# Gated linear attention's output product with the values as weights and the scores moving

## The chip, the cores and the metric

The kernel runs on one core of a Trainium2 chip. The metric is the device time of one execution in microseconds, as the median of several runs. TensorE multiplies matrices (a weight load, then a matmul that moves columns through the array), VectorE (DVE) and ScalarE (ACT) work on tiles, GpSimd (POOL) does small work here, SyncE issues transfers. Each engine has its own queue, which it works through in order; engines meet only at semaphores.

## The reference, cut to what matters

The reference is one block: gated linear attention, a mixture of experts with attention, an attention with position bias, and the mixture again, on an input of 16 batch elements x 256 tokens x 128 channels in fp32. The part in question is the first one. For each batch element it has 4 heads with 16 key channels, 32 value channels and 64 memory slots, and runs two recurrences over the tokens:

```
hk = hk * g + k (x) s      ok = q . hk          (first recurrence)
qv = softmax(ok)
hv = hv * g + s (x) v      ov = qv . hv         (second recurrence)
o  = ov * rsqrt(mean(ov*ov) + eps) * gnorm_w * silu(gate),   x = x + o @ Wo
```

The kernel writes each recurrence as masked products. The second becomes, per head, a score matrix B of 256 x 256 with the part above the diagonal masked off, and ov = B times the values (256 tokens x 32 channels). This last product is what is changed.

## The kernel before, in words

The stage works on one batch element (256 tokens, two blocks of 128) at a time, in 17 steps: `step(b, c, r)` does the second half of element b and the first half of element c = b + 1 together, so that the two interleave on each engine. The first step has no second half and the last one no first half; steps 0 to 15 below are counted by b. The loop body holds two steps. The order on each engine is written out by hand in that engine's `step`.

TensorE's step is: `read_keys` (b) with its transposes (lines 465 and 477 to 479), `turn_x` and `project` (c, lines 487, 495, 500), `turn_p` (b), `sums` (c), `read_values` of heads 0 and 1 (b, lines 458 and 459), `rotate` (c, line 520), `read_values` of heads 2 and 3, `turn_v` (c, line 525), `out` (b, lines 542 to 544), the key scores `keys` of the four heads (c, lines 458 and 459 again, with 32 rows where `read_values` has 64), `project_out` (b, lines 559 and 563). The helper `causal_pair` makes each head's scores of one matmul of 256 columns and one of 128, as the block above the diagonal is not computed; the 384 columns of a head lie side by side in `g_B`. Each fp32 matmul of these is two instructions in the trace, a transpose is one.

VectorE masks each head's scores out of PSUM into `g_B` (line 335), two heads after the first `read_values`, and two after the rotation of the keys. Then follow `squares` (the copy of the product out of PSUM into `g_o` at line 342, the squares in `g_sq`, their sums), two key masks of c (line 327), the `gate` (lines 350, 353, 357) which needs GpSimd's inverse root (line 417), two more key masks, the reciprocals and the residual.

ScalarE copies the transposed values into `g_vs` (line 449) and later the transposed gated result into `g_oT` (line 452).

In `out` the scores are the weights (128 x 128) and the values move, 32 columns at a time; the result lies with the tokens on the partitions, so that VectorE can use it at once. Each head waits for its own mask:

```
for h in range(GH):
    pe.wait_ge(G["Bm"].sem, G["Bm"].at(b, h + 1))
```

Of the kernel before, what the change touches and what calls it, by code (L numbers as in the profile page):

```python
# [14 lines left out]
P = 128  # L15
D = 128
B, T = 16, 256
NT = B * T // P
TB = T // P
# [3 lines left out]
GH, GM, GK, GV, KS = 4, 64, 16, 32, 4  # L23
PAD = KS - 1
CAUSAL = T + P
# [41 lines left out]
def build(nc, io):  # L67
    with ExitStack() as ctx:
        def sb(name, shape, dt=F32):
            return ctx.enter_context(nc.sbuf_tensor(name, shape, dt))  # L70
# [5 lines left out]
        def sig(name, per):  # L76
            signals.append(Signal(ctx.enter_context(nc.semaphore(name)), per))
            return signals[-1]
# [4 lines left out]
        ident, identb = sb("ident", [P, P]), sb("identb", [P, P], BF16)  # L83
# [18 lines left out]
        g_A, g_B = sb("g_A", [P, GH * CAUSAL]), sb("g_B", [P, GH * CAUSAL])  # L102
# [3 lines left out]
        g_v, g_o, g_sq, g_oT = (sb(n, [P, T]) for n in ("g_v", "g_o", "g_sq", "g_oT"))  # L106
# [54 lines left out]
        g_vs, g_sgs = [g_v[:], room[3][:, 0:T]], [g_sg[:], room[3][:, T:2 * T]]  # L161

        ps = [ctx.enter_context(nc.psum_tensor(f"ps{i}", [P, 512], F32)) for i in range(8)]
# [31 lines left out]
        G = {n: sig("g_" + n, p) for n, p in dict(  # L195
            st=2, mv=2, ve=1, rstd=1, xn=2, xT=1, xnT=1, qk=1, v=1, sg=1, eqkv=2, qkv=2, eg=2,
            sgt=2, rotd=1, qc=1, rs=1, qkr=1, clip=2, E=1, A=GH, Am=GH, Z=1, rz=1, ok=1, okz=1, mx=1, okm=1, ek=1,
            sm=1, smr=1, qv=1, pv=1, tE=1, tP=1, tv=1, ET=1, pT=1, vt=1, Bt=GH, Bm=GH, o=1, oc=1, sq=1, ss=1, sv=1,
            orstd=1, o1=1, o2=1, o3=1, oT=1, oTs=1, y=1, x=1).items()}


# [45 lines left out]
        def gla_steps(eng, step):  # L247

            step(None, 0, 1)
            with eng.Fori(0, B // 2 - 1) as i:  # L250
                for r in range(2):
                    step(i * 2 + r, i * 2 + (r + 1), r)
            step(B - 2, B - 1, 0)
            step(B - 1, None, 1)

        def gla_vector(dve):
# [81 lines left out]
            vh = lambda tile_: tile_.rearrange("p (a c) -> p a c", c=GV)  # L338

            def squares(b):  # L340
                dve.wait_ge(G["o"].sem, G["o"].at(b, 1))
                nc.vector.tensor_copy(g_o[:], ps[6][:, 0:T]).then_inc(G["oc"].sem, 1)
                dve.wait_ge(G["oc"].sem, G["oc"].at(b, 1))
                nc.vector.tensor_tensor(g_sq[:], g_o[:], g_o[:], ALU.mult).then_inc(G["sq"].sem, 1)
                dve.wait_ge(G["sq"].sem, G["sq"].at(b, 1))
                nc.vector.tensor_reduce(g_ss[:], vh(g_sq[:]), AXX, ALU.add).then_inc(G["ss"].sem, 1)  # L346
# [17 lines left out]
            def step(b, c, r):  # L364
# [21 lines left out]
                if second:  # L386
                    squares(b)
# [33 lines left out]
        def gla_scalar(act):  # L421
            def step(b, c, r):
                q, second, first = 1 - r, b is not None, c is not None
                if second:
                    act.wait_ge(G["tE"].sem, G["tE"].at(b, 1))
                    nc.scalar.copy(g_ET[:], ps[5][:]).then_inc(G["ET"].sem, 1)
                if first:
                    act.wait_ge(G["xT"].sem, G["xT"].at(c, 1))
                    nc.scalar.copy(g_xnT[:, PAD:], ps[3][:, 0:T]).then_inc(G["xnT"].sem, 1)
                if second:  # L430
                    act.wait_ge(G["okm"].sem, G["okm"].at(b, 1))
                    nc.scalar.activation(g_ek[:], g_ok[:], ACT.Exp).then_inc(G["ek"].sem, 1)
                if first:
                    act.wait_ge(G["sg"].sem, G["sg"].at(c, 1))
                    act.wait_ge(G["sgt"].sem, G["sgt"].at(c, 0))
                    for t in range(TB):
                        nc.scalar.activation(g_eg[:, t * D:(t + 1) * D], ps[1 + t][:, T:T + D], ACT.Tanh, scale=0.5).then_inc(G["eg"].sem, 1)
                    act.wait_ge(G["qk"].sem, G["qk"].at(c, 1))
                    nc.scalar.activation(g_e[:, 0:2 * T], ps[0][:], ACT.Tanh, scale=0.5).then_inc(G["eqkv"].sem, 1)
                    act.wait_ge(G["v"].sem, G["v"].at(c, 1))  # L440
                    nc.scalar.activation(g_e[:, 2 * T:], ps[3][:, T:2 * T], ACT.Tanh, scale=0.5).then_inc(G["eqkv"].sem, 1)
                    act.wait_ge(G["clip"].sem, G["clip"].at(c, TB))
                    nc.scalar.activation(g_Es[q], g_sc[:], ACT.Exp).then_inc(G["E"].sem, 1)
                if second:
                    act.wait_ge(G["tP"].sem, G["tP"].at(b, 1))
                    nc.scalar.copy(g_pT[:], ps[7][:]).then_inc(G["pT"].sem, 1)
                if first:
                    act.wait_ge(G["tv"].sem, G["tv"].at(c, 1))
                    nc.scalar.copy(g_vs[q], ps[3][:, 0:T]).then_inc(G["vt"].sem, 1)
                if second:  # L450
                    act.wait_ge(G["oT"].sem, G["oT"].at(b, 1))
                    nc.scalar.copy(g_oT[:], ps[7][:, 0:T]).then_inc(G["oTs"].sem, 1)

            gla_steps(act, step)

        def gla_tensor(pe):
            def causal_pair(out, lhs, rhs):
                nc.tensor.matmul(out[:, 0:T], lhs[:, 0:P], rhs, start=True, stop=True)
                return nc.tensor.matmul(out[:, T:CAUSAL], lhs[:, P:T], rhs[:, P:T], start=True, stop=True)
# [23 lines left out]
            def turn_x(c):  # L483
                pe.wait_ge(G["xn"].sem, G["xn"].at(c, TB))
                pe.wait_ge(G["vt"].sem, G["vt"].at(c, 0))
                for t in range(TB):
                    ins = nc.tensor.transpose(ps[3][:, t * P:(t + 1) * P], g_xn[:, t * P:(t + 1) * P], ident[:])
                ins.then_inc(G["xT"].sem, 1)
# [16 lines left out]
            def turn_p(b):  # L505
                pe.wait_ge(G["pv"].sem, G["pv"].at(b, 1))
                pe.wait_ge(G["x"].sem, G["x"].at(b, 0))
                turn(ps[7], g_pv).then_inc(G["tP"].sem, 1)
# [9 lines left out]
            def rotate(c):  # L518
                pe.wait_ge(G["qkv"].sem, G["qkv"].at(c, 1))
                nc.tensor.matmul(ps[1][:], rot[:], g_qkv[:, 0:2 * T], start=True, stop=True).then_inc(G["rotd"].sem, 1)  # L520
# [15 lines left out]

            def out(b, r):
                pe.wait_ge(G["vt"].sem, G["vt"].at(b, 1))
                for h in range(GH):
                    pe.wait_ge(G["Bm"].sem, G["Bm"].at(b, h + 1))  # L540
                    a, v = h * CAUSAL, h * GV
                    nc.tensor.matmul(ps[6][:, v:v + GV], g_B[:, a:a + P], g_vs[r][:, v:v + GV], start=True, stop=True)
                    nc.tensor.matmul(ps[6][:, P + v:P + v + GV], g_B[:, a + P:a + T], g_vs[r][:, v:v + GV], start=True, stop=False)
                    ins = nc.tensor.matmul(ps[6][:, P + v:P + v + GV], g_B[:, a + T:a + CAUSAL], g_vs[r][:, P + v:P + v + GV],
                                           start=False, stop=True)
                ins.then_inc(G["o"].sem, 1)

            def keys(c, h):
                if not h:
                    pe.wait_ge(G["qkr"].sem, G["qkr"].at(c, 1))  # L550
                if h >= 2:
                    pe.wait_ge(G["Am"].sem, G["Am"].at(c, h - 1))
                rows = slice(32 * h, 32 * h + 32)
                causal_pair(ps[h % 2], g_qk[rows, T:2 * T], g_qk[rows, 0:T]).then_inc(G["A"].sem, 1)
# [12 lines left out]
            def step(b, c, r):  # L567
                q, second, first = 1 - r, b is not None, c is not None
                if second:
                    read_keys(b, r)  # L570
                if first:
                    turn_x(c)
                    project(c)
                if second:
                    turn_p(b)
                if first:
                    sums(c, q)
                if second:
                    read_values(b, range(2))
                if first:  # L580
                    rotate(c)
                if second:
                    read_values(b, range(2, GH))
                if first:
                    turn_v(c)
                if second:
                    out(b, r)
                if first:
                    for h in range(GH):
                        keys(c, h)  # L590
                if second:
                    project_out(b)
# [1224 lines left out]
```

## Time and profile before

| what | value |
|---|---|
| median of 3 runs | 2023.9 us (2012.5 to 2026.64) |
| the profiled execution's own time | 2014.74 us |
| its span, first to last instruction | 2012.9 us |
| mean granted clock of TensorE over the span | 0.822 |
| TensorE busy, share of the span | 1601.7 us, 80% |
| VectorE busy | 1125.5 us, 56% |
| ScalarE busy | 719.1 us, 36% |

The span is that of one profiled execution, and all durations of rows come from it. A timeline row merges instructions of one line that follow one another: its first number is the start of the first, the second the time until the end of the last, and xN is how many there are. The idle time of the engine before the row, and what ended it, stand in brackets. PE is TensorE's matmul and PEld its weight load. A granted clock of 1.00 is 2.4 GHz, 0.50 is 1.2 GHz.

### The profile page before, as it was taken

The page shows a single profiled execution, that of the slowest core. Times are in us where ns is not written, and L with a number is a line of the kernel's source. Part 1 is how long each engine was busy: PE and PEld are TensorE (multiplying, and loading weights), DVE is VectorE, ACT ScalarE, POOL GpSimd, SP SyncE. Part 2 cuts the span into 40 slices and gives each one's busy share as a digit, 9 for nine tenths or more (in the row PEclk, how much of TensorE's full clock was granted, in tenths as well). Part 3 has the DMA queues.
Part 4 walks back from the last instruction along what each step waited for, and adds up shares of the span by engine and source line. Part 5 has one row for each costly group of instructions (what it writes and reads, how often), then busy time and mean ns, then how long its engine had stood idle before and what let it go on. Part 6 is the DMA issues. An engine that isn't in the chain of part 4 may idle for free.

```text
span 2012.9 us, 39617 instructions
## 1 busy us (share of the span) xinstructions
PE 1601.7 (80%) x11828; PEld 1000.5 (50%) x11829; DVE 1125.5 (56%) x3020; ACT 719.1 (36%) x1476; POOL 579.1 (29%) x1059
## 2 busy tenths in 40 slices
PE   3889889898626888887497799999945887888498
PEld 2677767777512444444375244444422444444276
DVE  2665665666426877773243465565425777775243
ACT  0111111111003655564242044454512565565143
POOL 1010000100032455542243222222022454553234
PEclk9767677676667998897698599999966898898599
DMA  6000000000041333430223333333122333331122
GB/s 187 1 0 0 0 0 0 0 0 0 0 104 44 87 87 90 90 81 18 65 79 103 79 81 82 79 81 73 27 63 59 81 92 86 84 91 39 48 79 58
DMA packets 125168, 116.66 MB, mean 58 GB/s; under 512 B 17255, under 2 KB 107885, under 8 KB 125028
## 3 DMA queue, kind: packets, MB, share of 16 engines
q1 hardware_dynamic: 119396, 102.34, 22.2%
q0 software_dynamic: 5632, 12.63, 1.8%
q8 instruction: 66, 1.08, 0.2%
q14 instruction: 74, 0.61, 0.1%
HBM read 61.13 MB, written 53.65 MB: 57 GB/s over the span
## 4 chain that ended last, share of the span: by engine, by line
PE 64%; DVE 14%; issue 8%; POOL 6%; SPq 3%; ACT 3%; DMA 1%; DVEq 0%; POOLq 0%; ACTq 0%
PE ps L1174 5%; PE ps L500 5%; PE ps L1221 5%; PE ps L1486 4%; PE ps L1500 3%; PE ps L1225 3%; PE ps L1179 3%; PE ps L1240 2%; PE ps L495 2%; PE ps L1186 2%; DVE a_nm L703 2%; PE ps L1147 2%; DVE g_e L703 2%; PE ps L1491 2%; PE ps L1181 2%
## 5 line engine op out<-in xcount | busy, mean ns | idle before, releaser
L1068 ACT ACTIVATE a_P<-ps 128x512 f32<-128x512 f32 (+1 forms) x384 | 215.3, 565 | 257.3 <-PE ps L1195 249.6
L703 DVE TENSOR_REDUCE a_nm<-ps 128x2 f32<-128x512 f32 x256 | 167.9, 682 | 68.5 <-PE ps L1186 65.1
L707 DVE TENSOR_REDUCE g_e<-ps 128x3 f32<-128x384 f32 x256 | 139.2, 555 | 110.6 <-PE ps L1186 104.0
L703 DVE TENSOR_REDUCE g_e<-ps 128x2 f32<-128x512 f32 x256 | 168.6, 681 | 55.6 <-PE ps L1186 54.0
L1179 PE MATMUL ps<-a_ks,a_qs 54*128 54x256 bf16 x384 | 107.9, 304 | 99.1 <-DVE a_nm L703 61.2
L1190 PE MATMUL ps<-a_qs,a_ks 57*128 57x256 bf16 x576 | 162.8, 290 | 2.5 <-ACT a_P L1068 1.2
L1186 PE MATMUL ps<-a_ks,a_qs 54*128 54x256 bf16 x576 | 160.6, 300 | 0.0
L1195 PE MATMUL ps<-a_qs,a_ks 57*128 57x256 bf16 (+1 forms) x576 | 148.9, 265 | 0.0
L1179 PEld LDWEIGHTS ps<-a_ks,a_qs 54*128 54x128 bf16 x384 | 35.4, 95 | 184.9 <-DVE a_nm L703 94.8
L890 POOL TENSOR_SCALAR a_ve<-a_mv 128x2 f32<-128x2 f32 x112 | 24.7, 220 | 347.0 <-DVE a_mv L650 346.9
L414 POOL TENSOR_SCALAR g_sv<-g_ss 128x8 f32<-128x8 f32 x16 | 3.2, 198 | 351.6 <-DVE g_ss L346 351.6
L879 POOL DMA_INDIRECT row_sorted<-a_row,a_pr x64 | 65.6, 1025 | 126.0 <-DVE a_pr L635 116.2
L500 PE MATMUL ps<-g_xnT,g_wc 128*128 128x256 f32 x384 | 97.8, 416 | 0.0
L1174 PE MATMUL ps<-later_k,identb 128*128 128x384 bf16 x256 | 90.1, 354 | 8.9 <-DVE g_e L707 8.5
L1068 ACT ACTIVATE g_rt<-ps 128x512 f32<-128x512 f32 (+1 forms) x96 | 53.9, 562 | 117.1 <-PE ps L1195 117.0
L500 PEld LDWEIGHTS ps<-g_xnT,g_wc 128*128 128x128 f32 x384 | 84.0, 219 | 22.4 <-issue 9.7
L1486 PE MATMUL ps<-m_w,g_o 128*128 x160 | 87.9, 632 | 1.7 <-issue 1.0
L893 POOL TENSOR_TENSOR a_rs<-a_ve,neg_half 128x2 f32<-128x2 f32 x112 | 82.4, 735 | 21.0 <-POOL a_ve L890 21.0
L1174 PE MATMUL ps<-later_q,identb 128*128 128x384 bf16 x256 | 84.3, 329 | 1.7 <-ACT a_P L1068 0.6
L1532 ACT ACTIVATE g_o<-ps,a_colsf 128x128 f32<-128x128 f32 x80 | 36.6, 458 | 115.0 <-PE ps L1478 114.8
L1073 ACT COPY g_A<-ps 128x512 f32<-128x512 f32 x96 | 55.9, 583 | 47.8 <-PE ps L1225 47.6
L1563 DVE COPY g_ek<-ps 128x512 f32<-128x512 f32 x40 | 27.7, 691 | 76.9 <-PE ps L1491 73.8
(306 smaller groups left out, 4714.2 us busy)
## 6 DMA issues: line engine op xcount, KB each, us to landing
qk_parts<-a_pt SPq DMA_DIRECT2D x192, 96.0 KB, 2.3
qk_parts<-a_pt SPq DMA_DIRECT2D x288, 64.0 KB, 2.1
a_qs<-qk_parts SPq DMA_DIRECT2D x72, 192.0 KB, 3.7
a_ks<-qk_parts SPq DMA_DIRECT2D x72, 192.0 KB, 4.3
g_A<-row_sorted SPq DMA_DIRECT2D x40, 128.5 KB
g_B<-row_sorted SPq DMA_DIRECT2D x40, 128.5 KB, 2.1
g_wc<-qk_parts SPq DMA_DIRECT2D x24, 192.0 KB, 4.0
g_cw<-qk_parts SPq DMA_DIRECT2D x24, 192.0 KB, 4.4
```

What stands on the lines that cost most here:

```text
L500: ins = nc.tensor.matmul(out, g_wc[:, (n * KS + s) * P:(n * KS + s + 1) * P], g_xnT[:, s:s + T], start=(s == 0), stop=(s == KS - 1))
L703: nc.vector.tensor_reduce(a_nms[r % 2].rearrange("p (t h) -> p t h", t=TB)[:, :, slot(h)], ps[h % 2][:].rearrange("p (t c) -> p t c", t=TB ...
L707: nc.vector.tensor_reduce(a_m3s[r % 2][:, 3 * slot(h):3 * slot(h) + 3], ps[h % 2][:, 0:CAUSAL].rearrange("p (t c) -> p t c", c=P), AXX, AL ...
L893: nc.gpsimd.tensor_tensor(a_rs[li][:], a_ve[li][:], neg_half[:, 0:TB], ALU.pow).then_inc(S[f"rstd{li}"].sem, 1)
L1068: nc.scalar.activation(a_P[h % NP][:, 0:W], ps[2 + h % 2][:, 0:W], ACT.Exp).then_inc(S["PT"].sem, 1)
L1174: nc.tensor.matmul(out[:, 0:CAUSAL], identb[:], later[:], start=True, stop=False)
L1179: nc.tensor.matmul(out[:, 0:T], q[:, 0:P], kk, start=True, stop=True)
L1186: nc.tensor.matmul(out[:, cols], q[:, P:T], kk, start=ffn, stop=True).then_inc(S["S"].sem, 1)
L1190: nc.tensor.matmul(out[:, 0:T], kk[:, 0:P], q, start=ffn, stop=ffn)
L1195: nc.tensor.matmul(out[:, last[0]], kk[:, P:T], last[1], start=ffn, stop=True).then_inc(S["ST"].sem, 1)
L1221: nc.tensor.matmul(bank[col:col + VA, c:c + T], va[:, 0, h, :], a_P[h % NP][:, 0:T], start=True, stop=not ffn)
L1486: nc.tensor.matmul(ps[r][:], m_zT[r], m_w1[:, bass.ds(e * HID, HID)], start=True, stop=True).then_inc(M["h"].sem, 1)
```

## The change: what it does

The values become the weights, 128 tokens x 32 channels per head, and the masked scores move: 256 columns from the first token block, and 128 from the second, added onto the columns of the later tokens. The four heads write partitions 0 to 31, 32 to 63, 64 to 95 and 96 to 127 of one PSUM bank, so the result lies with the channels on the partitions. `out` waits for all four masks ahead of its first matmul. ScalarE copies the result into `g_sq`, which is not in use at that time, and TensorE transposes it back in two blocks (`turn_out`), which stands in the queue between the key scores of heads 1 and 2. VectorE's copy of line 342 then reads the transposed result from the other half of the bank. The semaphore `o` now counts to three in an element: product, copy, transposes.

```diff
--- before.py
+++ after.py
@@ -195,7 +195,7 @@
         G = {n: sig("g_" + n, p) for n, p in dict(
             st=2, mv=2, ve=1, rstd=1, xn=2, xT=1, xnT=1, qk=1, v=1, sg=1, eqkv=2, qkv=2, eg=2,
             sgt=2, rotd=1, qc=1, rs=1, qkr=1, clip=2, E=1, A=GH, Am=GH, Z=1, rz=1, ok=1, okz=1, mx=1, okm=1, ek=1,
-            sm=1, smr=1, qv=1, pv=1, tE=1, tP=1, tv=1, ET=1, pT=1, vt=1, Bt=GH, Bm=GH, o=1, oc=1, sq=1, ss=1, sv=1,
+            sm=1, smr=1, qv=1, pv=1, tE=1, tP=1, tv=1, ET=1, pT=1, vt=1, Bt=GH, Bm=GH, o=3, oc=1, sq=1, ss=1, sv=1,
             orstd=1, o1=1, o2=1, o3=1, oT=1, oTs=1, y=1, x=1).items()}
 
 
@@ -338,8 +338,8 @@
             vh = lambda tile_: tile_.rearrange("p (a c) -> p a c", c=GV)
 
             def squares(b):
-                dve.wait_ge(G["o"].sem, G["o"].at(b, 1))
-                nc.vector.tensor_copy(g_o[:], ps[6][:, 0:T]).then_inc(G["oc"].sem, 1)
+                dve.wait_ge(G["o"].sem, G["o"].at(b, 3))
+                nc.vector.tensor_copy(g_o[:], ps[6][:, T:2 * T]).then_inc(G["oc"].sem, 1)
                 dve.wait_ge(G["oc"].sem, G["oc"].at(b, 1))
                 nc.vector.tensor_tensor(g_sq[:], g_o[:], g_o[:], ALU.mult).then_inc(G["sq"].sem, 1)
                 dve.wait_ge(G["sq"].sem, G["sq"].at(b, 1))
@@ -448,6 +448,8 @@
                     act.wait_ge(G["tv"].sem, G["tv"].at(c, 1))
                     nc.scalar.copy(g_vs[q], ps[3][:, 0:T]).then_inc(G["vt"].sem, 1)
                 if second:
+                    act.wait_ge(G["o"].sem, G["o"].at(b, 1))
+                    nc.scalar.copy(g_sq[:], ps[6][:, 0:T]).then_inc(G["o"].sem, 1)
                     act.wait_ge(G["oT"].sem, G["oT"].at(b, 1))
                     nc.scalar.copy(g_oT[:], ps[7][:, 0:T]).then_inc(G["oTs"].sem, 1)
 
@@ -536,13 +538,20 @@
 
             def out(b, r):
                 pe.wait_ge(G["vt"].sem, G["vt"].at(b, 1))
+                pe.wait_ge(G["Bm"].sem, G["Bm"].at(b, GH))
                 for h in range(GH):
-                    pe.wait_ge(G["Bm"].sem, G["Bm"].at(b, h + 1))
                     a, v = h * CAUSAL, h * GV
-                    nc.tensor.matmul(ps[6][:, v:v + GV], g_B[:, a:a + P], g_vs[r][:, v:v + GV], start=True, stop=True)
-                    nc.tensor.matmul(ps[6][:, P + v:P + v + GV], g_B[:, a + P:a + T], g_vs[r][:, v:v + GV], start=True, stop=False)
-                    ins = nc.tensor.matmul(ps[6][:, P + v:P + v + GV], g_B[:, a + T:a + CAUSAL], g_vs[r][:, P + v:P + v + GV],
-                                           start=False, stop=True)
+                    nc.tensor.matmul(ps[6][v:v + GV, 0:T], g_vs[r][:, v:v + GV], g_B[:, a:a + T], start=True, stop=True)
+                for h in range(GH):
+                    a, v = h * CAUSAL, h * GV
+                    ins = nc.tensor.matmul(ps[6][v:v + GV, P:T], g_vs[r][:, P + v:P + v + GV], g_B[:, a + T:a + CAUSAL],
+                                           start=False, stop=True, skip_group_check=True)
+                ins.then_inc(G["o"].sem, 1)
+
+            def turn_out(b):
+                pe.wait_ge(G["o"].sem, G["o"].at(b, 2))
+                for t in range(TB):
+                    ins = nc.tensor.transpose(ps[6][:, T + t * P:T + (t + 1) * P], g_sq[:, t * P:(t + 1) * P], ident[:])
                 ins.then_inc(G["o"].sem, 1)
 
             def keys(c, h):
@@ -586,7 +595,12 @@
                 if second:
                     out(b, r)
                 if first:
-                    for h in range(GH):
+                    for h in range(2):
+                        keys(c, h)
+                if second:
+                    turn_out(b)
+                if first:
+                    for h in range(2, GH):
                         keys(c, h)
                 if second:
                     project_out(b)
```

## Rows read from the trace of the kernel before

**Rows 1.** Page, parts 1 and 4: busy time of the engines; chain by engine.

```profile
PE 1601.7 (80%) x11828; PEld 1000.5 (50%) x11829; DVE 1125.5 (56%) x3020; ACT 719.1 (36%) x1476; POOL 579.1 (29%) x1059
...
PE 64%; DVE 14%; issue 8%; POOL 6%; SPq 3%; ACT 3%; DMA 1%; DVEq 0%; POOLq 0%; ACTq 0%
```

**Rows 2.** Chain of waits, step 8: start us, us, what.

```profile
324.11 0.44 DVE g_o L342
...
328.71 0.43 DVE g_o L357
...
329.19 0.70 PE ps L559 x2
```

**Rows 3.** Timeline, step 8: start us, us, engine line operation, count, idle time before.

```profile
318.16 0.71 PE L458 MATMUL ps<-g_pT,g_ET 64*128 64x256 f32 x4
...
318.69 0.39 PE L459 MATMUL ps<-g_pT,g_ET 64*128 64x128 f32 x4
...
321.04 0.44 PE L525 MATMUL ps<-ident,g_qkv 128*128 128x128 f32 x2
...
321.31 0.31 PE L542 MATMUL ps<-g_v,g_B 128*128 128x32 f32 x2
...
321.51 0.37 ACT L449 COPY a_ks<-ps 128x256 f32<-128x256 f32 x1 [4.48 <-PE ps L525]
...
321.77 1.01 DVE L335 TENSOR_TENSOR g_B<-ps,tri 128x384 f32<-128x384 f32 x2
...
323.69 0.39 PE L544 MATMUL ps<-g_v,g_B 128*128 128x32 f32 x2
...
324.00 1.06 PE L458 MATMUL ps<-g_qk 32*128 32x256 f32 x4
...
324.83 0.66 PE L459 MATMUL ps<-g_qk 32*128 32x128 f32 x4
```

**Rows 4.** Timeline, step 2.

```profile
132.64 1.02 DVE L335 TENSOR_TENSOR g_B<-ps,tri 128x384 f32<-128x384 f32 x2
...
134.87 0.71 PE L458 MATMUL ps<-g_qk 32*128 32x256 f32 x4
134.98 0.42 DVE L342 COPY g_o<-ps 128x256 f32<-128x256 f32 x1 [1.32 <-PE ps L544]
...
135.41 0.39 PE L459 MATMUL ps<-g_qk 32*128 32x128 f32 x4
```

**Rows 5.** Busy time by stretch; the value before DMA share is the granted clock.

```profile
122.90:136.40 13.50, 12.25 (x79) 9.84 (x77) 7.08 (x15) 2.35 (x5) 0.00 (x0) 1.00 0.00 0
...
310.70:324.10 13.40, 12.75 (x79) 10.40 (x77) 8.28 (x17) 2.38 (x6) 0.00 (x0) 1.00 0.00 0
324.30:344.60 20.30, 17.59 (x64) 14.03 (x63) 13.68 (x28) 2.41 (x6) 2.77 (x4) 0.50 0.00 0
```

**Rows 6.** Chain of waits, step 8: the convolution projections.

```profile
310.16 5.47 PE ps L500 x24
```

**Rows 7.** Timeline, last step.

```profile
537.47 1.59 PE L458 MATMUL ps<-g_pT,g_ET 64*128 64x256 f32 x4 [0.70 <-DVE g_B L335]
...
538.46 1.03 PE L459 MATMUL ps<-g_pT,g_ET 64*128 64x128 f32 x4
539.12 1.02 DVE L335 TENSOR_TENSOR g_B<-ps,tri 128x384 f32<-128x384 f32 x2 [1.34 <-PE ps L459]
...
544.78 0.42 DVE L342 COPY g_o<-ps 128x256 f32<-128x256 f32 x1 [4.64 <-PE ps L544]
```

**Rows 8.** Timeline of VectorE, three other steps.

```profile
419.70 0.42 DVE L342 COPY g_o<-ps 128x256 f32<-128x256 f32 x1 [1.33 <-PE ps L544]
...
450.62 0.42 DVE L342 COPY g_o<-ps 128x256 f32<-128x256 f32 x1 [1.32 <-PE ps L544]
...
514.71 0.42 DVE L342 COPY g_o<-ps 128x256 f32<-128x256 f32 x1 [1.32 <-PE ps L544]
```

**Rows 9.** Line 342: what its engine sat idle for, us, times.

```profile
  PE ps L544: 24.5, 16
```

## The prediction

> **What bounds the kernel now.** First the shares: TensorE is busy for 80% of the span and holds 64% of the chain that ended last, VectorE 14% [rows 1]. That says where the time is, not what this edit is worth, since the edit touches one stage, the gated linear attention, whose 16th and last output product ends just before 544.78 us [rows 7]. So I read the chain of waits inside one of its steps [rows 2]: once the output product's last matmuls (line 544) are done, VectorE's copy of the product (342) starts at 324.11, then come squares, GpSimd's power and the three gate operations (the last is 357), and 5.08 us after that copy TensorE's transposes of the gated result (559) at 329.19, on which the rest of the step hangs. In between TensorE computes the next element's key scores and waits. Whatever makes the copy of line 342 start later therefore moves the step's end by as much; what only makes TensorE less busy between 324 and 329 gains nothing. The number that decides is the distance from the end of the masks (335) to that copy.
>
> The order of time in the same step [rows 3] shows what it is now. The last two masks run from 321.77 to 322.78. The output product starts at 321.31, before them: its loop waits head by head, so heads 0 and 1 are computed under the masks of heads 2 and 3. It is 24 short matmuls, the last end at 324.08, and the copy starts 1.33 us after the last mask (1.32 in step 2, 133.66 to 134.98 [rows 4]). The clock matters beside this: TensorE is granted 1.00 (2.4 GHz) from the projections to about the output product and 0.50 (1.2 GHz) from there to the next projections [rows 5]; in step 8 it has fallen just after 324.1, 1.4 us behind the masks' end, in step 2 only after 136.4, at least 2.7 us behind it.
>
> **The change, part by part.**
>
> Removed: 24 matmuls, and the head start under the masks. The new product waits for all four masks before its first matmul. At full clock the old one needed 2.8 us of TensorE, but only 1.3 us of it lay behind the masks: this 1.3 us is all that can be won in a step, and the rest of the saving is time in which TensorE now stands idle.
>
> Added on the same path, at full clock, counted from the end of the masks:
>
> (a) the wait itself: 0.06 us, from the gate's end (328.71 + 0.43) to line 559's start at 329.19 [rows 2].
>
> (b) the product. Each head is one matmul of 256 moving columns and one of 128, each of two passes, 16 instructions. No row shows a split of the array by columns. From below, if four heads run entirely side by side with no switching: 2 x 0.228 + 2 x 0.11 = 0.68 us, 0.228 us being a 256-column fp32 pass (24 in 5.47 us, line 500 [rows 6]) and 0.11 its half. From above, if each waits for the one before: 8 x 0.228 + 8 x 0.11 = 2.7 us. The nearest row is the value scores, whose two heads lie in two row halves of the array, with the same 256 and 128 columns: from the first matmul at 318.16 to the last end at 319.08 it is 0.92 us for both heads [rows 3], where one after the other would be 1.35 us; the next matmul can start some 0.06 us before that end. I take 0.86 us until TensorE is free and 0.92 us until the data is there.
>
> (c) ScalarE's new copy, 256 columns out of PSUM: line 449 has this shape, 0.37 us, with 0.04 us before it (321.48 to 321.51); 0.41 us. ScalarE is free then, and behind the new wait it has only the copy of line 452, which needs the gate anyway.
>
> (d) the key scores of heads 0 and 1, now between product and transposes in TensorE's queue: 134.87 to 135.80 in step 2 at full clock [rows 4], 324.00 to 325.49 in step 8, where the clock fell [rows 3]. They cover (c); so the transposes start at 0.06 + 0.86 + 0.86 = 1.78 us at full clock.
>
> (e) the two transposes: line 525 has 0.44 us at full clock, line 559 0.69 us at the low one. Then 0.04 us to the copy.
>
> The copy at full clock is thus at 1.78 + 0.44 + 0.04 = 2.26 us, 0.94 us later than now. With the clock falling at 1.4 us, as in step 8, the keys have run about 0.5 us of their 0.86 and the remaining 0.36 takes 0.72, then the slow transposes: 2.14 + 0.69 + 0.04 = 2.87, 1.55 us later. With keys and transposes all slow: 0.92 + 1.43 + 0.69 + 0.04 = 3.08, 1.75 us later. I take the mean of the two steps seen, 1.25 us, with 0.75 (the lower end of b) and 1.75 as ends.
>
> Costs nothing: keys of heads 2 and 3 behind the new wait (they need a mask that VectorE does only after the squares, as now); VectorE's two key masks, 1.0 us under GpSimd's part, which moves with the rest; the copy of line 342, same size. No DMA and nothing on the queues of SyncE or GpSimd moves.
>
> The last step has no next element, hence no keys, and there the change gains: at the low clock the old product trails the masks by 4.64 us (540.14 to 544.78 [rows 7]). The new: 0.06, then 2.02 us by the value scores in that step (537.47 to 539.49), 0.41, 0.05, 0.69, 0.04: 3.27 us, 1.37 us earlier.
>
> **Sum.** 15 steps x 1.25 = 18.7, less 1.4: +17 us. Against the profiled execution (2014.74 us, span 2012.9) that is 2032; its time lies 9 us under the median of the runs shown, 2023.9, so I name 2041. The ends 0.75 and 1.75 give +10 and +25. A second unknown widens this: the steps differ by themselves, according to when the clock rises in them. The copies of line 342 at 419.70 and 450.62 lie 30.92 us apart, while the three steps from 419.70 to 514.71 average 31.67 [rows 8]. Later copies shift all following risings; I allow 0.5 us a step, 7 us, either way. The likeliest case's own range is +3 to +32: 2027 to 2056.
>
> **Rivals.**
>
> Program order inside the product. The trace shows row halves progressing freely: four matmuls of line 458, two per head, start before the first of line 459 [rows 3], though in the code head 0's line 459 stands ahead of head 1's. For column groups that is open. If they kept order, head h+1's first pass could start only beside head h's second: five slots for each set instead of two, 5 x 0.228 + 5 x 0.11 = 1.69 us, 1.0 us more at full clock, up to 2.0 where it has fallen; at 1.5, 15 x 2.75 - 1.4 + 2.0 = +42, 2066. The Trainium skill, "TensorE: Matmul & The Clock Gate", section "What overlaps and what doesn't", states that matmuls start and end strictly in program order, which would bring this about; this case's rows of line 458 speak against it for rows, and no run yet shows columns.
>
> No packing: the change doesn't do what it says, the four heads run one after another. Product 2.7 us at full clock, 2.0 over (b), mostly at the low clock, 3 us: 15 x 4.25, and 2.6 net in the last step, +66, 2090. Against it: the row halves did run side by side.
>
> Clock falls earlier. TensorE now idles some 1.3 us before the product (321.48 to 322.84) and does less; if it is taken down before the product in all steps, 0.06 + 1.85 + 1.49 + 0.69 + 0.04 - 1.32 = 2.8 us a step, +41, 2065. For it: the clock already falls in this neighbourhood. Against: product and keys follow at once.
>
> Not slower, by the clock's rise. If the shifted steps all have the rise as early as the shortest step shown, each gains 31.67 - 30.92 = 0.75 us, and where the clock also holds through the transposes the delay is 0.94: 15 x 0.19 - 1.4 = +1.5, 2025. It decides once the mean step shrinks by as much as the delay. For it: steps of 30.92 us do occur; against: long steps stand among them, and the new delay has no reason to hold the good phase.
>
> **Chances.** Forecast 0.57; program order 0.15; no packing 0.10; early fall 0.06; not slower 0.12. Faster by over 1% needs more than the last rival gives and is a tail of it, 0.03. Within 1% (20 us, about what a measurement of this kernel can tell from no change): the rest of that rival, 0.09, and rather more than half of the forecast, 0.32, in all 0.41. Slower: 0.25 + 0.15 + 0.10 + 0.06 = 0.56. The range 2020 to 2068 takes in the forecast's own, most of the last rival and of the two at 2065; no packing and tails, under 0.2, lie outside.
>
> **What would show it.** The copy of line 342 should start some 1.9 to 3.1 us after the last mask instead of 1.32, and 3.3 instead of 4.64 in the last step. The new matmuls' first starts of the four heads should lie close together; spaced by 0.23 us or more they show order or no packing. The idle time of VectorE before the copy, 24.5 us now in 16 steps [rows 9], should grow by about 17. The granted clock around the product shows whether it fell early. I would be wrong first in (b), and next in how the clock's steps meet the longer steps.

## The result and the profile after

The changed kernel takes 2039.07 us (median of 17 runs, 2032.7 to 2054.57) against 2030.04 us for the kernel before in the same comparison (17 runs, 2012.5 to 2037.55). The ratio is 1.0065, with a 95% interval from 1.0046 to 1.0085: by the ratio slower by about 13 us (the two medians lie 9 us apart), clear of zero and within 1%. The profiled execution has a span of 2030.8 us, 17.9 more than that of before; both are single executions, and their times lie 6 and 15 us under these medians.

TensorE does less and the kernel takes longer. These are the lines of the page that answer to [rows 1]:

```profile
PE 1583.8 (78%) x11732; PEld 969.7 (48%) x11733; DVE 1124.9 (55%) x3020; ACT 724.2 (36%) x1492; POOL 578.2 (28%) x1059
...
PE 63%; DVE 17%; issue 8%; POOL 5%; SPq 3%; ACT 3%; DMA 1%; DVEq 0%; POOLq 0%; ACTq 0%
```

TensorE is busy for 17.9 us less and has 96 matmuls fewer; ScalarE has 16 copies more. In the chain VectorE's share rose from 14% to 17%: the masks, which used to lie beside TensorE's work, have become part of the chain. The chain of waits (start us, us, what) shows it. In step 8 of the kernel before it comes to VectorE's copy through TensorE alone, from the rotation to the old product, past the masks:

```profile
319.09 1.05 PE ps L520 x2
...
321.11 0.37 PE ps L525 x2
321.47 0.14 PE ps L542 x2
...
323.63 0.22 PE ps L543 x2
323.85 0.24 PE ps L544 x2
```

In step 7 of the changed kernel it goes through the masks (line 544 is now the first set of the new product, 547 the second, 460 and 461 the keys, 554 the transposes back):

```profile
300.74 1.03 DVE g_B L335 x2
301.77 0.14 issue
301.90 0.64 PE ps L544 x8
302.54 0.22 PE ps L547 x8
302.76 0.64 PE ps L460 x4
303.40 0.22 PE ps L461 x4
303.62 0.38 PE ps L554 x2
304.00 0.02 issue
304.03 0.44 DVE g_o L342
```

From the last mask's end (301.77) to VectorE's copy (304.03) it is 2.26 us, where it was 1.32 [rows 4]; the whole way is now in line. ScalarE's copy is not in the chain, the keys cover it. The same stretch in the order of time gives the new operations (start, us, engine line operation, count, idle time before):

```profile
301.90 0.64 PE L544 MATMUL ps<-g_B,a_ks 128*32 128x256 f32 x8 [1.47 <-DVE g_B L335]
...
302.33 0.43 PE L547 MATMUL ps<-g_B,a_ks 128*32 128x128 f32 x8
...
302.69 0.71 PE L460 MATMUL ps<-g_qk 32*128 32x256 f32 x4
...
302.82 0.37 ACT L452 COPY g_sq<-ps 128x256 f32<-128x256 f32 x1 [1.97 <-PE ps L547]
...
303.55 0.44 PE L554 MATMUL ps<-ident,g_sq 128*128 128x128 f32 x2
304.03 0.42 DVE L342 COPY g_o<-ps 128x256 f32<-128x256 f32 x1 [2.27 <-PE ps L554]
```

Sixteen passes end 0.86 us after the first starts. One after the other, 8 passes of 256 columns alone would take 1.8 us by [rows 6]: the four column groups run side by side. In the chains, two old passes of 32 moving columns take 0.22 us (line 543), and so do all eight new ones of 128 (line 547). TensorE stands idle for 1.47 us before the product, as it waits for all masks.

Step 3 shows a step in which the clock fell early, and below it the last step, which has no keys:

```profile
168.41 1.02 DVE L335 TENSOR_TENSOR g_B<-ps,tri 128x384 f32<-128x384 f32 x2
...
171.01 0.65 PE L461 MATMUL ps<-g_qk 32*128 32x128 f32 x4
171.59 0.69 PE L554 MATMUL ps<-ident,g_sq 128*128 128x128 f32 x2
172.31 0.42 DVE L342 COPY g_o<-ps 128x256 f32<-128x256 f32 x1 [2.89 <-PE ps L554]
...
560.10 0.68 PE L547 MATMUL ps<-g_B,a_ks 128*32 128x128 f32 x8
...
561.99 0.42 DVE L342 COPY g_o<-ps 128x256 f32<-128x256 f32 x1 [2.87 <-PE ps L554]
```

The distance is 2.89 us in step 3, with the later keys and the transposes at half speed, and 2.87 in the last step, where it was 4.64 [rows 7]. Over all 16 steps VectorE's idle time before the copy, the answer to [rows 9], is

```profile
  PE ps L554: 39.9, 16
```

so 15.4 us more than the 24.5 of before: 17.2 more in the 15 steps with keys, 1.8 less in the last.

### The profile page after: what moved, and what is told of

Its sections match the earlier page's. It is cut to its first block, busy times and chain, and to the rows that moved or that the text cites. A ratio compares the mean times of both kernels' runs of the same rounds, so it can differ in the third digit from the quotient of the medians.

```text
span 2030.8 us, 39483 instructions
## 1 busy us (share of the span) xinstructions
PE 1583.8 (78%) x11732; PEld 969.7 (48%) x11733; DVE 1124.9 (55%) x3020; ACT 724.2 (36%) x1492; POOL 578.2 (28%) x1059
## 4 chain that ended last, share of the span: by engine, by line
PE 63%; DVE 17%; issue 8%; POOL 5%; SPq 3%; ACT 3%; DMA 1%; DVEq 0%; POOLq 0%; ACTq 0%
PE ps L1188 5%; PE ps L1235 5%; PE ps L502 5%; PE ps L1500 4%; PE ps L1514 3%; PE ps L1239 3%; PE ps L1193 3%; PE ps L1254 3%; DVE a_nm L717 2%; PE ps L497 2%; PE ps L1200 2%; PE ps L1161 2%; DVE g_e L717 2%; PE ps L1268 2%; PE ps L1505 2%
## 5 line engine op out<-in xcount | busy, mean ns | idle before, releaser
L1235 PE MATMUL ps<-g_sc,a_va 128*32 128x256 f32 x192 | 69.6, 449 | 0.6 <-ACT g_pv L1082 0.6
```

What stands on the lines that cost most here:

```text
L1235: nc.tensor.matmul(bank[col:col + VA, c:c + T], va[:, 0, h, :], a_P[h % NP][:, 0:T], start=True, stop=not ffn)
```

## The experiments

Each run is read in two ways. The distance from the end of the last mask to the copy of line 342 comes from the profiled execution and repeats to 0.01 us at a given clock. The time is a median with an interval, and single executions of one kernel spread over 25 us and more; a part of that lies outside the stage: from its end to the end of the span the profiled executions differ between 1455 and 1478 us, though no edit touches that part. All ratios are to the kernel before.

**Is it the wait for all masks, or the way back?** Theory: both lie in one line; the product takes as long behind the last mask as one head does, and copy, keys and transposes come after it. Three runs take one piece each.

head_waits, each head's own wait in place of the common one:

```
-    pe.wait_ge(G["Bm"].sem, G["Bm"].at(b, GH))
     for h in range(GH):
+        pe.wait_ge(G["Bm"].sem, G["Bm"].at(b, h + 1))
         a, v = h * CAUSAL, h * GV
...
```

> The changed kernel, but each head's first matmul waits only for its own mask again. Theory (the four heads run side by side, so the product takes as long after the last mask as one head does): the distance from the last mask's end to the copy of line 342 stays at 2.27 us in steps with full clock, at most 0.1 less, and the time is that of the changed kernel within 0.2%. Rival (waiting for all four masks is what costs the time, since the head start is lost): the distance falls by about 1 us a step and the time by some 15 us, back to that of the kernel before.

Measured: 2037.74 us, ratio 1.0068 (1.0027 to 1.0110), the time of the changed kernel. The distance in step 7 (timeline), and the idle time before the copy in all 16 steps (us, times):

```profile
300.48 0.42 DVE L342 COPY g_o<-ps 128x256 f32<-128x256 f32 x1 [2.16 <-PE ps L554]
```

```profile
  PE ps L554: 34.7, 16
```

In a step at full clock it is 0.11 us less, as the theory has it, and not 1 us less; the rival falls. What the theory did not foresee: all 15 steps have 2.16, none 2.8 or 2.9, because the clock no longer falls in this stretch (the last section). That ends the stage 7.4 us earlier in the profiled execution (562.4 against 569.8), which the medians don't show.

old_all_masks, the kernel before with the common wait:

```
     pe.wait_ge(G["vt"].sem, G["vt"].at(b, 1))
+    pe.wait_ge(G["Bm"].sem, G["Bm"].at(b, GH))
     for h in range(GH):
-        pe.wait_ge(G["Bm"].sem, G["Bm"].at(b, h + 1))
...
```

> The kernel before, with the wait for all four masks put ahead of its output product, nothing else. Theory (the old product is hidden under the masks for 1.5 of its 2.8 us): the distance from mask to copy grows from 1.32 to about 2.98 us at full clock and up to 4.4 where the clock falls, +25 to +45 us in all, slower than the changed kernel. Rival (the wait costs nothing, the delay of the change is its copy and transposes alone): the kernel before within 0.3%.

Measured: 2070.55 us, ratio 1.0236 (1.0166 to 1.0306), 42 us over the kernel before's 2028.44. The product's first and last row in one step, and the copy, from the timeline:

```profile
276.35 0.38 PE L542 MATMUL ps<-g_v,g_B 128*128 128x32 f32 x2 [1.47 <-DVE g_B L335]
...
279.96 0.61 PE L544 MATMUL ps<-g_v,g_B 128*128 128x32 f32 x2
...
280.61 0.42 DVE L342 COPY g_o<-ps 128x256 f32<-128x256 f32 x1 [4.41 <-PE ps L544]
```

The distances are 3.02 to 4.52 us in the steps with keys. With a product that isn't packed, the head start under the masks is worth 42 us by the medians (34 to 62 by the interval). The packed product gives it up and is still faster than this kernel by some 30 us.

no_turn, the changed kernel without the way back:

```
-    act.wait_ge(G["o"].sem, G["o"].at(b, 1))
-    nc.scalar.copy(g_sq[:], ps[6][:, 0:T]).then_inc(G["o"].sem, 1)
...
-    nc.vector.tensor_copy(g_o[:], ps[6][:, T:2 * T]).then_inc(G["oc"].sem, 1)
+    nc.vector.tensor_copy(g_o[:], ps[6][:, 0:T]).then_inc(G["oc"].sem, 1)
...
-                    turn_out(b)
```

> The changed kernel without ScalarE's copy and the transposes back: VectorE copies the channel-major product directly, so the output is not the reference's. Theory: the distance is 0.06 + 0.92 + 0.04 = 1.02 us in steps with full clock, 0.30 less than in the kernel before, and about 1.7 instead of 4.64 in the last step: 15 x 0.30 + 2.9 = 7 us faster than the kernel before, 24 us (1.2%) faster than the changed one. Rival (the way back is hidden, the wait for the masks is the cost): as slow as the changed kernel.

Measured: 2002.07 us, ratio 0.9867 (0.9801 to 0.9934). The timeline of one step:

```profile
317.38 0.43 PE L545 MATMUL ps<-g_B,g_v 128*32 128x128 f32 x8
...
317.86 0.42 DVE L342 COPY g_o<-ps 128x256 f32<-128x256 f32 x1 [1.06 <-PE ps L545]
```

and the idle time before the copy in all steps:

```profile
  PE ps L545: 17.6, 16
```

The distance is 1.06 us (1.02 expected) and 1.71 in the last step (1.7 expected), 6.8 us less than before in all. The product alone thus beats the old one, and the way back takes 1.21 us a step at full clock (2.27 less 1.06), more than the gain. The time moved by more than the 7 us expected: the stage ends 15.5 us earlier than before (537.1 against 552.6), as the copies follow each other every 30.6 to 31.0 us, where it was 30.9 to 32.7, and the granted clock rises 18.3 to 18.7 us behind the last mask of the step before, where it was 18.5 to 21.9. The medians differ by 26 us, with an interval from 13 to 40; what lies beyond the 15.5 is not explained.

**Is the packing real, and what is it worth?** one_group gives every matmul the full width, so that none can share the array:

```
-    nc.tensor.matmul(ps[6][v:v + GV, 0:T], g_vs[r][:, v:v + GV], g_B[:, a:a + T], start=True, stop=True)
+    nc.tensor.matmul(ps[6][:, 0:T], g_vs[r][:, 0:P], g_B[:, a:a + T], start=True, stop=True)
...
```

> The changed kernel with the values of all four heads as one set of 128 weight columns, so that every matmul fills the whole array and no two can run side by side; the output product is then not the reference's. Theory: the product takes 8 x 0.228 + 8 x 0.11 = 2.7 us at full clock instead of 0.86, the copy comes 1.8 us (full clock) to 3.5 us (clock fallen) later than in the changed kernel, 27 to 55 us over 16 steps: 1.3 to 2.7% slower than it. Rival (packing is worth little here, as the keys, the copy and the transposes set the distance): under 10 us slower than the changed kernel.

Measured: 2060.38 us, ratio 1.0188 (1.0110 to 1.0265), 1.2% over the changed kernel by the two ratios. The timeline of one step:

```profile
342.70 1.97 PE L544 MATMUL ps<-g_B,g_v 128*128 128x256 f32 x8 [1.46 <-DVE g_B L335]
...
344.50 1.05 PE L547 MATMUL ps<-g_B,g_v 128*128 128x128 f32 x8
...
346.82 0.42 DVE L342 COPY g_o<-ps 128x256 f32<-128x256 f32 x1 [4.27 <-PE ps L554]
```

From the first start the product now takes 2.85 us where the packed one took 0.86, and the copy comes 2.00 us later. That is close to the forecast of no packing at full clock. The total is just under what was expected (1.3 to 2.7%). The clock stays up here too: it falls some 8.2 us behind the last mask, so all 15 steps have 4.27 and the work after it runs at full speed for longer. The stage ends 21.5 us later than in the changed kernel, though the distances add up to 30.6 more.

**Which parts can be taken out of the line?** turn_first puts the transposes back ahead of all keys:

```
-                if first:
-                    for h in range(2):
-                        keys(c, h)
                 if second:
                     turn_out(b)
                 if first:
-                    for h in range(2, GH):
+                    for h in range(GH):
                         keys(c, h)
```

> The changed kernel with the transposes back directly behind the product, ahead of the key scores of heads 0 and 1. Theory (the keys, not ScalarE's copy, hold the transposes): they can start when the copy is done, at 0.06 + 0.92 + 0.41 + 0.05 = 1.44 us behind the last mask instead of 1.78; with 0.44 and 0.04 the copy of line 342 is at 1.92 instead of 2.27 us at full clock and about 2.0 to 2.2 instead of 2.8 to 2.9 where the clock falls early: 7 to 9 us less over 15 steps, some 0.4% faster than the changed kernel, still 8 us slower than the kernel before. Rival (the keys are needed early, by VectorE's masks behind the squares): the later keys delay those masks and the step gains nothing.

Measured: 2028.01 us, ratio 1.0012 (0.9976 to 1.0048). By the two ratios that is 0.5% faster than the changed kernel (0.4% expected); the 8 us by which it was to stay behind the kernel before don't show. Distances are 1.96 to 2.21 us in the steps with keys; 34.3 us in 16 steps, 5.6 less than the changed kernel, and the stage ends 6.8 us earlier. The timeline of step 7:

```profile
299.45 0.37 ACT L452 COPY g_sq<-ps 128x256 f32<-128x256 f32 x1 [1.97 <-PE ps L547]
...
299.88 0.44 PE L554 MATMUL ps<-ident,g_sq 128*128 128x128 f32 x2 [0.48 <-ACT g_sq L452]
...
300.35 0.42 DVE L342 COPY g_o<-ps 128x256 f32<-128x256 f32 x1 [1.96 <-PE ps L554]
```

The transposes now wait for ScalarE's copy and no longer for the keys, and the later keys hold nobody up. The keys were the cover of the copy, but a longer one than it needed.

old_early_masks, the kernel before with VectorE's masks of heads 2 and 3 ahead of the rotation's last addition (`rope` is split: `rope_sin` is its product at line 320, `rope` what follows):

```
...
                 if first:
                     silu_v(c)
-                    rope(c)
+                    rope_sin(c)
                 if second:
                     for h in range(2, GH):
                         mask_values(b, h)
+                if first:
+                    rope(c)
```

> The kernel before with the masks of heads 2 and 3 ahead of the last addition of the key rotation on VectorE. Theory: the masks end 0.69 us earlier, but the old product needs 2.8 us of TensorE from its start and is then bound by that: the copy starts at most 0.1 us earlier, and the time is the kernel before within 0.2%. Rival (the masks bound the old product): 0.5 us a step, 8 us faster.

Measured: 2027.26 us, ratio 0.9989 (0.9960 to 1.0019). Counted from the end of the rotation's product on VectorE (line 320), which this edit doesn't move, the copies start as before, 45.73 us in 15 steps against 45.74, though the masks end 0.74 us earlier in each. The masks don't bound the old product.

old_early_masks_late_v also puts `turn_v(c)` behind `out(b, r)`, and old_late_v does that alone:

```
-                if first:
-                    turn_v(c)
                 if second:
                     out(b, r)
+                if first:
+                    turn_v(c)
```

> The same, and the transposes of the values (line 525) put behind the output product, as only the next step reads them. Theory: the product starts 0.2 to 0.4 us earlier and so does the copy, 15 x 0.3 = 4.5 us faster than the kernel before (0.2%).

> The kernel before with one edit: the transposes of the values (line 525) behind the output product. Theory: the old product is bound by its own 2.8 us, so that it gains what it did together with the early masks, 0.17 us a step on the copy, some 3 to 9 us in all (0.1 to 0.4% faster than the kernel before). Rival (the masks bind it once it starts earlier): no gain without the early masks.

Measured: 2020.83 us, ratio 0.9954 (0.9923 to 0.9985), and alone 2020.71 us, ratio 0.9970 (0.9946 to 0.9993). Alone, every step with keys looks like this one of the timeline,

```profile
323.49 0.42 DVE L342 COPY g_o<-ps 128x256 f32<-128x256 f32 x1 [1.15 <-PE ps L544]
```

0.17 us less than [rows 4]; the size expected with both edits was 0.2 to 0.4, so it was set too high. The copies show that the masks add nothing. One reordered call makes the kernel before 0.3% faster.

turn_first_early_masks has the masks' order on top of turn_first:

> turn_first with the same order of the masks. Theory (the new product begins when the last mask ends, so all of the 0.69 us counts): the copy starts 0.6 to 0.7 us earlier in each step than with turn_first, at 1.24 us against the old place of the last mask, 0.08 us earlier than in the kernel before, and 1.8 us earlier in the last step: 0 to 4 us faster than the kernel before, about 0.8% faster than the changed kernel. Rival (the addition of the rotation, now behind the masks, makes the keys late): no gain over turn_first.

Measured: 2028.27 us, ratio 1.0005 (0.9964 to 1.0045). Counted from the end of line 320 the copies start 13.2 us earlier in 15 steps than in turn_first, 0.88 a step, and its profiled stage ends 14.5 us earlier; the medians of the two are equal. The intervals are 0.4% wide on each side, so a gain of some microseconds could hide, 14 hardly. But the profiled execution of this run is the shortest of its 12 (2011.79 us) and that of turn_first is among the longest (2036.43), so the 14.5 us need not be typical. This is left open.

all_three joins the three edits to the changed kernel: head_waits, turn_first and the early masks.

> The changed kernel with each head's own wait, the transposes back ahead of the keys, and the masks of heads 2 and 3 ahead of the rotation's last addition. Theory: the copy of line 342 stands about 1.85 us behind the last mask (2.16 with the head waits alone, less 0.31 for the order), the masks end 0.69 us earlier than in the kernel before, so the copy starts 1.85 - 0.69 - 1.32 = 0.16 us earlier than there, in the last step 2.3 us earlier: 5 us, 0.2% faster than the kernel before by these sums, and TensorE's clock falls later than in the changed kernel, as with the head waits alone. Rival (an edit that moves the copy by so little is lost in how the clock's risings meet the steps): no difference to the kernel before that can be measured.

Measured: 2012.68 us (12 runs, 2000.47 to 2027.58), ratio 0.9939 (0.9909 to 0.9968): 15 us under the median of the kernel before, and the fastest of the complete kernels here. Against the kernel before with its own reordering (old_late_v, 0.9970) some 0.3% is left, and the two intervals overlap. The distance is 1.83 in 15 steps (1.85 expected), and 2.73 in the last (2.34 expected). The timeline of step 7:

```profile
285.69 1.02 DVE L337 TENSOR_TENSOR g_B<-ps,tri 128x384 f32<-128x384 f32 x2
286.07 1.10 PE L548 MATMUL ps<-g_B,a_ks 128*32 128x256 f32 x7
...
287.01 0.38 PE L548 MATMUL ps<-g_B,a_ks 128*32 128x256 f32 x1
287.23 0.38 PE L551 MATMUL ps<-g_B,a_ks 128*32 128x128 f32 x2
287.64 0.37 ACT L456 COPY g_sq<-ps 128x256 f32<-128x256 f32 x1 [1.09 <-PE ps L551]
...
288.55 0.42 DVE L344 COPY g_o<-ps 128x256 f32<-128x256 f32 x1 [1.23 <-PE ps L558]
```

Seven of the eight passes of 256 columns start before or just after the last mask's end (286.71), only the last head's second one and the rest stand behind it. The stage ends at 541.2 us, 11.4 earlier than before. The distances from the end of line 320 account for 3.5 of that (42.3 against 45.7 in 15 steps) and the last step for 1.9; the other 6 go with the clock, which falls more than 5 us behind the masks in 14 of the 15 steps. The rival, no measurable difference, falls.

## Why the prediction came out as it did, point by point

**What bounds.** Right for the changed kernel: the distance from the last mask to the copy of line 342 set the step. In the kernel before the masks did not bind, as old_early_masks shows: they ended 0.74 us earlier and the copy stayed. The sum holds all the same, because the masks end at the same place in both kernels, 2.4 us after line 320 starts. The distance grew by 15.4 us over the stage, the stage's end moved by 17.2 us, the span by 17.9. In the same way old_all_masks and one_group lengthened both, and no_turn shortened both.

**Terms (a) to (e).** At full clock the copy was forecast at 2.26 us and stands at 2.27, and two small errors cancel in this. (a) was 0.06 and is 0.14 us, the time without work in the chain. (b) was taken from the row halves as 0.86 us until TensorE is free and 0.92 until the data is there; the keys start 0.79 us after the first pass (301.90 to 302.69) and the last pass ends after 0.86. (c) is 0.37 and hidden, as said; (d) is 0.86 (302.69 to 303.55); (e) with the way to the copy is 0.48, as forecast.

For (b) the prediction says that no row shows a split of the array by columns. The trace of before has such rows, in a later stage, where line 1221 writes four column groups with the shape of the new product's first set (timeline, granted clock 1.00):

```profile
709.35 0.64 PE L1221 MATMUL ps<-a_P,a_va 128*32 128x256 f32 x8
```

Eight passes take 0.64 us there, as in line 544 of the changed kernel. This row would have told the size of (b), and it speaks against two rivals, program order and no packing, which got 0.25 of the chance.

With the clock falling at 1.4 us the forecast was 2.87; steps 0, 3, 6, 9 and 12 of the trace, where it fell 1.3 to 1.4 us behind the mask, have 2.82 to 2.92.

**The mean of the steps.** 1.25 us was taken, 1.15 was measured (17.2 in 15 steps). The rise of the clock in the changed kernel repeats in threes, and two of three steps have a fall that comes late enough for the transposes to run at full clock. The mean of two steps of the old trace was a guess at this pattern, off by 0.1 us a step.

**The last step.** 1.37 us were to be gained, 1.77 were: the product at the low clock was priced with the two-head row of [rows 7], 2.02 us, but the passes ended 1.51 us after the first start (559.27 to 560.78).

**The sum and the named time.** +17 us by the profiled execution, +17.9 in its span. By the ratio it is 0.65%, 13 us, and the medians lie 9 us apart. That the named 2041 us lies 2 us from the measured 2039 is luck in part, two errors that cancel: the median of the kernel before was 6 us higher in the comparison, 2030 us and not the 2023.9 of the three runs shown, and the difference of the medians was 8 us smaller than the sum.

**The chances.** The forecast was the likeliest case, and it came. But it lay across the line of 1%, and with the rivals more was given to slower by over 1% (0.56) than to within 1% (0.41), where the result is. The two rivals that held 0.25 of that, program order and no packing, are out.

**The rivals.** Program order: the product takes 0.86 us and not 1.69, so heads do not wait for each other's passes. The rule that the prediction names from the Trainium skill ("TensorE: Matmul & The Clock Gate", "What overlaps and what doesn't") would have given five slots a set if head 0's two passes stand ahead of head 1's; the first 0.03 us of line 544 show the four heads starting together:

```profile
301.90 0.42 PE L544 MATMUL ps<-g_B,a_ks 128*32 128x256 f32 x4 [1.47 <-DVE g_B L335]
```

No packing: one_group shows what it would have been, 2.00 us a step more. Early fall: the clock fell at least 1.3 us behind the masks in every step with keys, not before the product. Not slower: the risings did fall into a pattern, which repeats every three steps, but not into the good phase; it added 1.7 us to the stage beyond the distances.

## What to carry to other kernels

An operation that TensorE finishes in a third of the time gains nothing where the old one ran under the work that feeds it; count only the part that stood behind the last input, and set against it everything that the new form puts in line after it. Here at most 1.3 us were to be won in a step; the product alone won 0.26, and the way back took 1.21. When the new form must wait for its last input, let the other inputs' share of the work go ahead, and order each engine's queue so that nothing stands between the pieces of the line: three such edits together turned 0.65% slower into 0.6% faster.

## What the runs showed of the hardware that was not expected

With work moved ahead of the last mask, TensorE's clock also stayed up longer. In the changed kernel TensorE stood idle for 1.47 us before the product and the clock fell 1.3 to 2.8 us behind the last mask in 14 of 15 steps. With head_waits, the same work but three heads' matmuls moved into that idle time, it fell 4.7 to 5.8 us behind it. With the unpacked product of one_group, the same idle time but 2.85 us of full-width work after it, it fell 8.2 us behind. What decides when it falls is left open, for idle time before the product does not do it alone: no_turn has the same 1.47 us, and there the clock fell 4.6 to 4.7 us behind the mask in 11 of 15 steps; the kernel before has none, and there it fell 1.2 to 2.9 us behind. The mean granted clock from 34 to 530 us is the third value from the end in three rows of busy time by stretch. The changed kernel:

```profile
34.00:530.00 496.00, 404.74 (x1926) 313.19 (x1924) 292.05 (x566) 77.58 (x181) 39.63 (x58) 0.71 0.00 0
```

head_waits:

```profile
34.00:530.00 496.00, 411.60 (x1960) 309.51 (x1959) 295.68 (x574) 78.33 (x183) 41.12 (x60) 0.77 0.00 0
```

one_group:

```profile
34.00:530.00 496.00, 394.77 (x1863) 313.80 (x1863) 283.18 (x549) 74.16 (x173) 39.63 (x58) 0.80 0.00 0
```

So a step's time is not the sum of its distances alone: one_group's distances add up to 30.6 us more than the changed kernel's, and its stage is 21.5 us longer. Four column groups with fp32 operands ran side by side, at 0.86 us from the first start to the last end for all four, where two row halves took 0.92 in the trace of before.
